# Attention stage: 64 matrix rows loaded and 32 copied on the chip, all loads issued by SyncE, six heads of matrix buffered

**Profiler page.** One profiled execution on the slowest core, in us unless ns is written; L12 is line 12 of the kernel. 1 busy time (PEld: TensorE's weight loads), 2 busy tenths in 40 slices (PEclk: granted clock), 3 DMA queues, 4 the chain that ended last, 5 costly groups with the idle time before them and its releaser, 6 DMA issues. The chain is left out here.

```text
span 3229.8 us, 51083 instructions
## 1 busy us (share of the span) xinstructions
PE 2704.9 (84%) x18316; PEld 1928.8 (60%) x18316; DVE 2028.0 (63%) x5579; ACT 1625.3 (50%) x2037; POOL 1657.7 (51%) x1358
## 2 busy tenths in 40 slices
PE   4677297888887988948998899999988959999998
PEld 2444287787777877835665565665655634555454
DVE  4665165666665656646666666666666648888885
ACT  2333255454554545527777677777776722222221
POOL 2333223323323233227777677777777735665565
PEclk7888677677776767759999999999999979999999
DMA  3999889999999999999999999999999832222110
GB/s 97 229 217 217 164 305 348 368 345 336 359 340 347 361 346 354 357 293 286 305 300 289 268 301 298 300 281 301 293 279 290 266 137 69 75 69 96 69 49 22
DMA packets 504781, 809.43 MB, mean 251 GB/s; under 512 B 236825, under 2 KB 266849, under 8 KB 469969
## 3 DMA queue, kind: packets, MB, share of 16 engines
q1 hardware_dynamic: 440528, 647.27, 61.0%
q10 hardware_dynamic: 51456, 117.46, 16.3%
q0 software_dynamic: 12544, 41.43, 4.3%
HBM read 465.95 MB, written 340.05 MB: 250 GB/s over the span
## 5 line engine op out<-in xcount | busy, mean ns | idle before, releaser
L847 POOL TENSOR_SCALAR t_neg<-t_neg,t_low 128x512 f32<-128x512 f32 x512 | 796.2, 1566 | 325.8 <-DVE t_low L1029 325.7
L729 DVE TENSOR_TENSOR d_r<-d_pq,d_r 128x1024 f32<-128x1024 f32 x512 | 620.6, 1224 | 440.7 <-PE d_pq L656 310.3
L1029 DVE CUSTOM_DVE_ANT_1 t_neg<-t_ps,t_r 128x512 f32<-128x512 f32 x1024 | 680.5, 686 | 281.1 <-issue 280.3
L704 ACT ACTIVATE d_r<-d_pk 128x1024 f32<-128x1024 f32 x512 | 520.0, 1030 | 523.3 <-PE d_pk L669 462.8
L1077 ACT ACTIVATE t_eT<-t_pt 128x1024 f32<-128x1024 f32 x512 | 522.6, 1021 | 273.6 <-PE t_pt L949 273.5
L949 PE MATMUL t_pt<-t_ident,t_neg 128*128 128x128 f32 x4096 | 633.9, 278 | 0.4 <-ACT t_eT L1077 0.3
L656 PE MATMUL d_pq<-d_win,d_q 96*128 96x128 bf16 x4096 | 501.1, 287 | 103.0 <-POOL d_q L608 76.0
L949 PEld LDWEIGHTS t_pt<-t_ident,t_neg 128*128 128x128 f32 x4096 | 532.6, 145 | 87.5 <-issue 10.9
L669 PE MATMUL d_pk<-d_win,d_k 96*128 96x128 bf16 x4096 | 479.2, 276 | 104.7 <-POOL d_k L608 61.9
L608 POOL COPY d_q<-d_q 32x4096 f32<-32x4096 f32 x64 | 236.5, 3697 | 597.2 <-DMA d_q<-q_chunks_scratch 597.2
L656 PEld LDWEIGHTS d_pq<-d_win,d_q 96*128 96x128 bf16 x4096 | 439.5, 189 | 136.0 <-POOL d_q L608 84.0
(11 more groups left out here) (143 smaller groups left out, 2417.0 us busy)
## 6 DMA issues: line engine op xcount, KB each, us to landing
r_scratch<-d_r SPq DMA_DIRECT2D x256, 1024.0 KB, 8.2
t_r<-r_scratch SPq DMA_DIRECT2D x1024, 256.0 KB, 8.3
d_q<-q_chunks_scratch ACTq DMA_DIRECT2D x64, 512.0 KB, 8.2
d_q<-q_chunks_scratch ACTq DMA_DIRECT2D x128, 256.0 KB, 11.6
t_kb<-k_chunks_scratch ACTq DMA_DIRECT2D x32, 512.0 KB, 9.2
q_chunks_scratch<-a_part SPq DMA_DIRECT2D x96, 128.0 KB, 3.7
q_rows_scratch<-a_part SPq DMA_DIRECT2D x96, 128.0 KB, 2.5
k_chunks_scratch<-a_part SPq DMA_DIRECT2D x96, 128.0 KB, 3.5
```

The source lines that it names most:

```text
L704: nc.scalar.activation(r[lc % 2][:, :, n * KR:(n + 1) * KR], pk[n % 2][:].rearrange("p r l -> p l r"), ACT.Copy).then_inc(k_out, 1)
L729: nc.vector.tensor_tensor(part, pq[n % 2][:], part, ALU.add).then_inc(q_added, 1)
L847: nc.gpsimd.tensor_scalar(neg[:, j % RING, t, :], neg[:, j % RING, t, :], low[:, j % RING, t:t + 1], None, ALU.subtract).then_inc(pool_sub, 1)
L1029: nc.vector.tensor_tensor_reduce(out=neg[:, j % RING, t, :].rearrange("p (c r) -> p c r", r=TB), in0=p_s[t % 2][:].rearrange("p (c r) -> p ...
```

**Starting point.**

- median of three runs: 3222.78 us
- the profiled execution's own time: 3231.58 us
- its span in the profile: 3229.8 us
- TensorE / VectorE / ScalarE / GpSimd busy over the span: 84% / 63% / 50% / 51%
- attention: first to last score product: 1440.3 to 2589.6 us
- granted TensorE clock, 1500 to 2500 us: 0.96 to 0.97

**Reference program.**

```python
q, k, v = heads(h @ Wq + bq), heads(h @ Wk + bk), heads(h @ Wv + bv)      # b h s d, d = 16
pos_emb = dist_emb[pos_l - pos_r + M - 1]
rel_q = jnp.einsum('bhld,lrd->bhlr', q, pos_emb)
rel_k = jnp.einsum('bhrd,lrd->bhlr', k, pos_emb)
scores = (jnp.einsum('bhqd,bhkd->bhqk', q, k) + rel_q + rel_k) / jnp.sqrt(D)
ctx = jnp.einsum('bhqk,bhkd->bhqd', jax.nn.softmax(scores, axis=-1), v)
```

**Change tried.** The 96 rows of q and of k are no longer all loaded. Three pieces each (32, 16 and 16 rows) are loaded to 64 partitions, by SyncE, in the queue of the matrix reads and ahead of the last part of the batch; GpSimd copies 32 rows from the loaded ones, four heads at a time, at four places of a batch (`COPIES`). TensorE waits for these copies group by group. The ring of matrix buffers goes from four heads to six; the room comes from `out`, which goes: VectorE scales `cs` in place, in a ring of three. The four `weigh` steps of a group are done two by two, and stores come half a group later. At the start of the stage the first rows are issued ahead of the first matrix reads.

```diff
+T_PAIR = 2 * D
+T_Q_LOADED, T_Q_COPY = ((0, 0, T_PAIR), (4 * D, 2 * D, D), (5 * D, 0, D)), T_PAIR
+T_K_LOADED, T_K_COPY = ((0, 0, T_PAIR), (2 * D, 2 * D, D), (3 * D, 0, D)), 2 * T_PAIR
...
-        RR = 4
+        RR = 6
...
-        cs = sb("t_cs", [P, 2, S])
+        CS = 3
+        cs = sb("t_cs", [P, CS, S])
-        out = sb("t_out", [P, 2, S])
...
+        COPIES = (12, 14, 15, 18)
+        AHEAD = RR - 1
...
+                def copy_rows(b, i, subtracted):
+                    heads = slice(b % 2 * H + GH * i, b % 2 * H + GH * (i + 1))
+                    pool.wait_ge(batch_loaded[b % 2], BATCH * (b // 2 + 1))
+                    later(pool, pool_sub, subtracted)
+                    nc.gpsimd.tensor_copy(
+                        qa[T_Q_COPY:T_Q_COPY + T_PAIR, 0, heads, :].rearrange("r h w -> r (h w)").bitcast(F32),
+                        qa[0:T_PAIR, 0, heads, :].rearrange("r h w -> r (h w)").bitcast(F32)).then_inc(batch_copied, 1)
+                    pool.wait_ge(batch_copied, 2 * (BG * b + i) + 1)
+                    nc.gpsimd.tensor_copy(
+                        kb[T_K_COPY:T_K_COPY + T_PAIR, :, heads, :].rearrange("r c h w -> r c (h w)").bitcast(F32),
+                        kb[0:T_PAIR, :, heads, :].rearrange("r c h w -> r c (h w)").bitcast(F32)).then_inc(batch_copied, 1)
+                    pool.wait_ge(batch_copied, 2 * (BG * b + i) + 2)
+                pool.wait_ge(ident_done, 1)
+                for i in range(BG):
+                    copy_rows(0, i, 0)
                 for n in range(NH + GH + 2):
                     head(n // U, n % U)
+                    for i in range(BG):
+                        b, j = divmod(n - COPIES[i], H)
+                        if j == 0 and 0 <= b < nb - 1:
+                            copy_rows(b + 1, i, 2 * (n + 1))
...
                         load_r(g, H * b + j, j)
+                        if b + 1 < nb and 0 <= j - AHEAD < len(pieces):
+                            if j == AHEAD:
+                                later(sp, scored, TT * H * b)
+                            load_rows(b + 1, j - AHEAD)
...
-                        if j % GH == GH - 1 and (not fixed or BG * b + k >= 3):
-                            store(b + (k - 3) // BG, (k - 3) % BG)
+                        if j % GH == 1 and BG * b + k >= 4:
+                            store(b + (k - 4) // BG, (k - 4) % BG)
+                for piece in range(len(pieces)):
+                    load_rows(0, piece)
...
-                        if k % GT in (6, 10, 14) and (not fixed or 0 <= G < NGR):
-                            weigh(G, (k // GT - 1) % 2, (k % GT - 6) // 4)
+                        if k % GT in (6, 14) and 0 <= G < NGR:
+                            for c in range(2):
+                                weigh(G, (k // GT - 1) % 2, (k % GT - 6) // 4 + c)
...
-                            if s == H // U - 1 and j == U - 1 and not last:
-                                pe.wait_ge(batch_loaded, BATCH * (b + 2))
+                            if j % GH == GH - 1 and not (last and s == H // U - 1 and j == U - 1):
+                                pe.wait_ge(batch_copied, 2 * (BG * b + (U * s + j) // GH + 2))
...
-                    later(dve, ctx_stored[par], STORE * stores)
-                    nc.vector.tensor_tensor(out[:, par, :], cs[:, par, :], p_i[:], ALU.mult).then_inc(scaled, 1)
+                    nc.vector.tensor_tensor(cs[:, G % CS, :], cs[:, G % CS, :], p_i[:], ALU.mult).then_inc(scaled, 1)
...
-                    later(act, scaled, G - 1)
-                    nc.scalar.activation(cs[:, par, :], p_c[:], ACT.Copy).then_inc(emptied, 1)
+                    later(act, ctx_stored[G % CS], STORE * (G // CS))
+                    nc.scalar.activation(cs[:, G % CS, :], p_c[:], ACT.Copy).then_inc(emptied, 1)
...
-                for piece in range(len(pieces)):
-                    load(0, piece)
```

More of the change, by code:

```diff
@@ L800, in attention @@
         ident_done = sem("t_ident_done")
-        batch_loaded = sem("t_batch_loaded")
-        BATCH = 16 * (len(A_RUNS) + len(B_RUNS))
+        batch_loaded = [sem(f"t_batch_loaded{u}") for u in range(2)]
+        BATCH = 16 * (len(T_Q_LOADED) + len(T_K_LOADED))
+        COPIES = (12, 14, 15, 18)
+        AHEAD = RR - 1
+        batch_copied = sem("t_batch_copied")
         v_loaded = [sem(f"t_v_loaded{i}") for i in range(2)]
@@ L819, in attention @@
         scaled = sem("t_scaled")
-        ctx_stored = [sem(f"t_ctx_stored{i}") for i in range(2)]
+        ctx_stored = [sem(f"t_ctx_stored{i}") for i in range(CS)]
         STORE = 16 * GH
@@ L884, in load_r @@
                         src = r_d[g][c, n - g * P, 0:NT * TB * TB].rearrange("(p x) -> p x", x=TT * TB)
-                        sp.dma_start(r[:, j % RR, c].rearrange("p t r -> p (t r)"), src).then_inc(r_loaded[j % RR], 16)
+                        sp.dma_start(r[:, n % RR, c].rearrange("p t r -> p (t r)"), src).then_inc(r_loaded[n % RR], 16)
                 def load_v(b, k):
@@ L897, in store, with load_rows @@
                     sp.wait_ge(scaled, BG * b + k + 1)
+                    G = BG * b + k
                     for j in range(GH):
                         row = (GH * k + j) * D
-                        sp.dma_start(cT_d[b, row:row + D, :], out[j * CT:j * CT + D, k % 2, :]
-                                     ).then_inc(ctx_stored[k % 2], 16)
+                        sp.dma_start(cT_d[b, row:row + D, :], cs[j * CT:j * CT + D, G % CS, :]
+                                     ).then_inc(ctx_stored[G % CS], 16)
+                pieces = [(qa, qf_d, run) for run in T_Q_LOADED] + [(kb, ks_d, run) for run in T_K_LOADED]
+                def load_rows(b, piece):
+                    u = b % 2
+                    g, b8 = b // GB, b % GB
+                    tensor, src, (row, stored, rows) = pieces[piece]
+                    sp.dma_start(tensor[row:row + rows, :, bass.ds(u * H, H), :].rearrange("r n h w -> r n (h w)"),
+                                  src[g, :, b8, stored:stored + rows, :, :].rearrange("n r h w -> r n (h w)")
+                                  ).then_inc(batch_loaded[u], 16)
                 def batch(g, pair, u):
                     b = 2 * pair + u
-                    fixed = isinstance(b, int)
                     for j in range(H):
                         load_r(g, H * b + j, j)
+                        if b + 1 < nb and 0 <= j - AHEAD < len(pieces):
+                            if j == AHEAD:
+                                later(sp, scored, TT * H * b)
+                            load_rows(b + 1, j - AHEAD)
                         k = j // GH
@@ L922, in _ @@
                         batch(g, last, u)
-                for k in range(BG - 3, BG):
+                for k in range(BG - 4, BG):
                     store(nb - 1, k)
-                for par in range(2):
-                    sp.wait_ge(ctx_stored[par], STORE * NGR // 2)
+                for i in range(CS):
+                    sp.wait_ge(ctx_stored[i], STORE * ((NGR - 1 - i) // CS + 1))
             @block.tensor
@@ L964, in weigh, with sums @@
                     last.then_inc(weighed, 1)
-                def sums(G, par):
+                def sums(G):
                     pe.wait_ge(emptied, G + 1)
@@ L970, in sums @@
                     for t in range(TT):
-                        last = nc.tensor.transpose(p_i[:, t * P:(t + 1) * P], cs[:, par, t * P:(t + 1) * P], ident[:])
+                        last = nc.tensor.transpose(p_i[:, t * P:(t + 1) * P], cs[:, G % CS, t * P:(t + 1) * P], ident[:])
                     last.then_inc(summed, 1)
@@ L992, in head @@
                         G = 2 * step + k // GT - 1
-                        if k % GT in (6, 10, 14) and (not fixed or 0 <= G < NGR):
-                            weigh(G, (k // GT - 1) % 2, (k % GT - 6) // 4)
+                        if k % GT in (6, 14) and 0 <= G < NGR:
+                            for c in range(2):
+                                weigh(G, (k // GT - 1) % 2, (k % GT - 6) // 4 + c)
                         G = 2 * step + k // GT - 2
-                        if k % GT == 2 and (not fixed or 0 <= G < NGR):
-                            weigh(G, k // GT % 2, TT - 1)
                         if k % GT == 4 and (not fixed or 0 <= G < NGR):
-                            sums(G, k // GT % 2)
+                            sums(G)
                         if k % GT == 9 and (not fixed or 0 <= G < NGR):
                             widen(G)
-                pe.wait_ge(batch_loaded, BATCH)
+                pe.wait_ge(batch_copied, 2)
                 score(0, 0, 0)
@@ L1025, in add @@
                     if t == 0:
-                        dve.wait_ge(r_loaded[j % RR], HEAD * (2 * step + j // RR + 1))
+                        dve.wait_ge(r_loaded[n % RR], HEAD * (n // RR + 1))
                     later(dve, turned, TT * (n - RING) + t + 1)
@@ L1030, in add @@
```

(16 more changed lines are left out.)

**After the run.** Change in run time: -1.6%.

The changed kernel takes 3168.5 us (median of four runs, 3163.84 to 3174.0) against 3219.25 us for the kernel before on the same chip: a ratio of 0.984, 95% interval 0.9803 to 0.9877. The profiled execution took 3172.79 us, its span 3171.0 us.

The account below looks back on a forecast made before the run. It took full DMA engines (share 103%) to bound the attention stage: 62 us from less row traffic plus 10 from an earlier start minus 15 for copies saves 57 us, giving 3165 us, range 3118 to 3215 us.

Parts of the forecast that it names:

- That the DMA limited the stage, by late matrices and a late last row load: Attention stage: DMA engines full at 103%; VectorE late 23 times, 86.7 us; TensorE waiting 15 times, 33.5 us.
- That the third of the row traffic was what would be worth 62 us: Attention stage: q10's share falls from 21.5% to 14.3%, saving 62 us over 240 heads if six buffers smooth the rest.
- The pace of the engines, 4.23 us a head: Last batch, no rows loaded: 13 heads in 55 us, TensorE the limit; taken as the pace reached instead of 4.49 us.
- the 1 us a batch that was charged: GpSimd's row copies: three pairs fall within four heads, charged at 1 us for each of 15 batches, 15 us.
- That pairing the weigh steps costs nothing: Weigh steps of a group, done two by two: claimed to move no work, with no time charged.
- A copy, 0.92 us by scaling a larger one: GpSimd: 32 x 4096 fp32 took 3.70 us, so 32 x 1024 takes about 0.92 us, eight of them 7.4 us a batch.
- That the copies cost time because three pairs lie within four heads: GpSimd: 0.8 us free a head is enough in sum, but the clustered pairs cost 1 us a batch.
- The start, 10 us sooner: Start of the attention stage: first rows, a third fewer and ahead of the matrix, start it about 10 us sooner.
- One queue for everything: Row loads join the matrix reads' queue; pace taken from the last batch's single queue, share 84.5%, with no charge.
- The strongest way to the other side, GpSimd as pace-setter at about 3240 us: Attention stage: GpSimd's late subtractions and rows before the matrix lose 5 us a batch; slower by over 0.5%: chance 0.08.

**Why the prediction was right in its size and only partly in its reason.**

The main cause of the measured 51 us is the ring of matrix buffers, six heads deep instead of four. In the changed kernel itself a ring of four takes 3233.1 us instead of 3168.5, which is no gain over before (3219.5). With all 96 rows loaded by ScalarE and nothing copied, the kernel takes 3264.7 us with four buffers and 3181.8 with six. The walk from before to after, by medians of runs that differ in one step:

| step | us |
|---|---|
| before | 3218 |
| paired weigh steps, scaling in place, later stores | 3222 |
| row loads in the first seven heads instead of thirteen | 3265 |
| ring of six heads of matrix | 3182 |
| 64 rows loaded, 32 copied by GpSimd | 3168 |
| loads in SyncE's queue | 3168 |

The runs stand on three chips, and beside them the kernel before took from 3217.7 to 3224.0 us, so a step of a few us is not resolved. The order of the steps matters too. The bunched loads cost 42 us with a ring of four; what they cost with six was not tried. And every run that varies the ring or the bytes has the loads bunched. Whether 64 rows with a ring of four would have gained something with the loads spread as before was not run, so this use of fewer bytes remains an open rival.

**That the DMA limited the stage, by late matrices and a late last row load: right.** Before, VectorE started late 23 times (86.7 us) and TensorE waited 15 times (33.5 us) at a batch's end. After, VectorE started late twice (8.4 us), in the first batch, and within the stage TensorE never waited for the row loads. The end of that second wait goes with the earlier loads and not with fewer bytes: with all 96 rows and a ring of four it is 34.2 us when the loads go out at every second head, and gone when they go out at each of the first seven.

**That the third of the row traffic was what would be worth 62 us, "if six buffers smooth the rest": this step failed.** I read a DMA share of 103% as a bound on bytes, and took the ring for an aid. The ring was the gain. A kernel that loads as much as before with six buffers is already 42 us faster, and moved 304 GB/s at the same share of 103% where before moved 291: a full share still had 5% in it. The Trainium skill ("Perfetto Trace Analysis", "Identifying the Most-Contended Engine") says to judge the DMA by how much of the memory's bandwidth it uses and not by occupancy, which misleads with 16 engines. The three rates at a share of 103 to 104%, 273, 291 and 304 GB/s, agree. The smaller loads, with their copies, bring 14 us on top.

**The pace of the engines, 4.23 us a head: too slow, and the sum came right by luck.** The prediction counted 13 heads of matrix reads issued in 55 us of the last batch. The last of those reads left 4 us before the end of that stretch. VectorE itself began a head every 3.75 or 4.18 us there, 15.86 us for four, which is 3.96 us a head. By that pace the same sum would have given (4.49 - 3.96) x 240 = 127 us in the place of 62. Two other terms made up for it. The copies take more than the 1 us a batch that was charged: with pairs of weigh steps and no copies some batches take 64.5 us, with the copies they take 68.3, so 3.8 us where GpSimd limits. And the DMA had no more than this to give: with the copies left out after the second batch the mean batch was 68.4 us and the kernel only 6 us faster. The two limits met at 68.3 us a batch, where the prediction had 68.7.

**That pairing the weigh steps costs nothing: not resolved in time, but the engines' pace changed.** With the pairing, the scaling in place and the later stores alone the kernel took 3222.4 us, against 3218.0 for before (ratio 1.0013, 0.9985 to 1.0041). But four heads without copies then take 16.12 us where nothing waits for the DMA, instead of 15.86. That is about 1 us a batch once the engines limit, some 16 us in all (an estimate), and the changed kernel without the pairing was not run.

**A copy, 0.92 us by scaling a larger one: it took 1.03 us.** The larger copy has 4096 elements a partition and takes 3.70 us, the small one 1024 and takes 1.03. The difference is (3.70 - 1.03) / 3072 = 0.87 ns an element, which leaves 0.14 us that do not shrink. The Trainium skill ("GPSIMD Engine Reference", "Elementwise — side-by-side cycle accounting") gives 1.03 cycles an element for a body bound by its read and write ports. At the 1.2 GHz of the example there, that is an estimate of 0.86 ns; the traces of these copies agree.

**That the copies cost time because three pairs lie within four heads: wrong.** With the copies one pair to each group of four heads the kernel took 3164.0 us and a batch 67.7 us, so clustering costs 0.6 us a batch. Each pair still lengthens its group from 16.1 to 16.9 us. GpSimd is busy 181 us in 200 either way, and with the pairs apart it still waits 1.3 us for VectorE once a group. So it is not simply full: a pair makes the subtractions behind it late for TensorE. Which hand-over sets the 0.8 us was not separated.

**The start, 10 us sooner: right, and it brought nothing by itself.** The first score product came 9.6 us sooner. Of that 8.7 us belong to the start: from the last work on the matrix in the stage before to the first score product it was 34.3 us, and is 25.6. But the first batch takes 79.2 us instead of 68.3. The excess lies in its heads 6 to 9 (counted from 0), 28 us instead of 16, where both late starts of VectorE are. The four pairs of copies ahead of GpSimd's first subtraction are not the reason, since with the loads in ScalarE's queue they are there too: then VectorE starts 7.7 us later (1439.1 us), the first batch is 70.8 us, and the kernel takes the same time.

**One queue for everything: the prediction charged nothing for it.** It took its pace from the last batch, where one queue served alone, but that batch held no row loads. For 64 rows the queue is harmless: 3168.0 us with two queues, 3168.5 with one. It would not have been for 96: 3292.2 us in one queue, 3181.8 in two. This gives the smaller loads with their copies another worth: in one queue they save 124 us, in two queues 14.

**The strongest way to the other side, GpSimd as pace-setter at about 3240 us: it came true as a mechanism, and not in its size.** After the change TensorE's transposes wait for GpSimd's subtractions, 40.9 us in 56 waits, and batches are equal. But they are 68.3 us long, still below the 72.5 us of before.

**What to carry to other kernels.**

When loads come late now and then and the share of the DMA engines is near 100%, try deeper buffers first: here two more heads of lead paid 64 to 83 us at equal bytes, with the side loads bunched, and removing a third of the side loads 14 to 33 us in two queues, 124 us in one. Take the engines' own pace from the starts of their instructions, and not from a count of transfers in a stretch: here the two gave 3.96 and 4.23 us a head. Do not turn a "full" DMA share into a price per byte before a run with more lead has shown that the rate cannot rise. And after such a change look at the lengths of equal pieces of work: here uneven ones went with late loads, equal ones with a limit in the engines. When the next limit lies at the same place, taking away the one that shows buys nothing more.

**What the runs showed of the hardware that had not been expected.**

The same row loads and matrix reads, the same ring, 20.9 MB a batch: from two queues 304 GB/s at a share of 102.8%, from SyncE's queue alone 273 GB/s at 104.1%, and 110 us between the kernels. With 64 rows in 1050 us: 96.8% for 304.8 MB in two queues, 101.6% for 304.7 MB in one, so a packet's time in one queue is about 5% longer there too, only hidden. One queue alone passes 100%, so a share over 100% does not need packets of two queues. The Trainium skill ("DMA: Bandwidth & Descriptors", "Rules for kernel authors") says that spreading DMAs over issuing engines does not help bandwidth, as they run on the same 16 engines. The measurement differs here, and decides. The order differs as well: at the start of the stage, in one queue, the first matrix read lands at 1430.9 us, behind the last row load (1430.4); in two queues it lands at 1413.3 us, and the last row load at 1433.1. Which part of the 110 us is the lower rate and which the order was not separated.

Bunching seven loads of 0.25 to 0.75 MB into seven heads instead of thirteen cost 42 us with a ring of four, at equal bytes. VectorE's late starts rose from 53.9 to 115.0 us with it.
